# A transformer block on one core: the half tile of the output projection moves from behind the third tile of scores to behind the fourth

## Chip, core and metric

The kernel runs on one core of a Trainium2 chip. The metric is the device time of one execution in microseconds; of several runs the median is given. A core has four compute engines with a queue each: TensorE (PE in the profile: matrix products into PSUM), ScalarE (ACT), VectorE (DVE) and GpSimd (POOL). SyncE (SP) issues the transfers. Each engine works through its own list of instructions in order; between engines there are only semaphores.

## What is computed

One transformer block with modulation by a condition, over 4 batches of 512 tokens of 256 numbers:

```python
mod = silu(c) @ W_mod + b_mod
sh_msa, sc_msa, g_msa, sh_mlp, sc_mlp, g_mlp = split(mod, 6)
x = x + g_msa * attention(layernorm(x) * (1 + sc_msa) + sh_msa, W_qkv, W_out, b_out)   # 16 heads of 64
x = x + g_mlp * (gelu((layernorm(x) * (1 + sc_mlp) + sh_mlp) @ W1 + b1) @ W2 + b2)
```

Attention takes the softmax over the 512 keys of each head, without a mask; its output (1024 wide: 16 heads of 64) times `W_out` (1024 x 256) is the output projection.

## The kernel before

**Split operands.** Every product is made from f16 halves: an operand is held as a high part and the rest as a low part, and `split_product` (L1039) issues three matmuls (high by high, high by low, low by high) where one would do.

**Pairs.** The attention runs over 32 pairs of heads (4 batches of 8 pairs), numbered j = 0 to 31, then three turns more that only drain. The function `pair(j, m)` exists once for each engine and gives the order of its work, written out by hand; m is j modulo 6. For one pair each of the 4 tiles of 128 queries gives scores of 128 x (2 heads x 512 keys). The steps of a tile go round the engines: TensorE makes the scores (`score`, L1156); VectorE takes the negated row maximum (`row_max`, L877); ScalarE the exponentials in place in PSUM with their sums (`exps`, L623, two instructions); VectorE the reciprocals (`reciprocals`, L883); ScalarE the high half of the probabilities (`high_half`, L633, two instructions); VectorE the low half (`low_half`, L891, two instructions); SyncE turns both halves by DMA transposes (L345). Three buffers in PSUM hold scores, so the fourth tile of a pair takes the buffer of the first and must wait for its low half (`lo_made`, L1152). The same turn of the loop projects k and q of the next pair (`project`, copied out of PSUM by VectorE in `k_part` L867 and `q_part` L872), v of this pair (`project_v`, L1097, copied by ScalarE in `v_part`, L648), and the products of probabilities and v of pair j-2 (`values`, L1114, in quarters 0 to 3 of the keys). GpSimd splits the copies of v, k, q and of finished outputs into halves (L443 and L445, L483 and L485).

**One PSUM buffer for four guests.** `ps_proj` is written in turn by the projection of k, the half tile of the output projection, the projection of q, and the projection of v. Each must wait until the one before it has been copied out.

**The half tile.** In the pairs 16 to 31 each turn also makes one half tile of the output projection for batches 0 and 1: `early_chunk(j)` is j - 16, and `early_out` (L1228) accumulates 4 pairs of heads, 12 matmuls of 256 columns, in `ps_proj`. ScalarE copies it out in `read_early` (L650, the instruction is on L656) and raises `early_read`. GpSimd adds two halves and the bias every second pair (`add_early`, L488).

**TensorE's order in a pair** (L1160 to L1223): scores 0, scores 1, k of j+1, scores 2, the half tile (waits for `k_copied`), values 0 and 1, q of j+1 (waits for `early_read`), scores 3, values 2 and 3, v of j (waits for `q_copied`). **ScalarE's order** (L662 to L681): exps 0, the copy of finished outputs (L642), high half 0, exps 1, `read_early`, exps 2, high halves 1 and 2, exps 3, `v_part`, high half 3. **VectorE's order** (L896 to L922): row maximum 0, low half 3 of the pair before, k copy, reciprocals 0, row maxima 1 and 2, low half 0, reciprocals 1, q copy, reciprocals 2, row maximum 3, low halves 1 and 2, reciprocals 3.

After the pairs the rest of the output projection and the feed-forward part run batch by batch.

Of the kernel before, what the change touches and what calls it, by code (L numbers as in the profile page):

```python
# [41 lines left out]
def dit_block_kernel(nc, x, cond, W_mod, b_mod, W_qkv, W_out, b_out, W1, b1, W2, b2, out):  # L42
# [18 lines left out]
    with ExitStack() as ctx:  # L61
# [3 lines left out]
        def sem(name):  # L65
            return ctx.enter_context(nc.semaphore(name))
# [157 lines left out]
        early_read = sem("early_read")  # L224
# [4 lines left out]
        k_made, k_copied, k_hi_ready, k_ready = (sem(n) for n in ("k_made", "k_copied", "k_hi_ready", "k_ready"))  # L229
        q_made, q_copied, q_hi_ready, q_ready = (sem(n) for n in ("q_made", "q_copied", "q_hi_ready", "q_ready"))  # L230
        v_made, v_copied, v_hi_ready, v_ready = (sem(n) for n in ("v_made", "v_copied", "v_hi_ready", "v_ready"))
# [44 lines left out]
        def ln_part(j):  # L276

            b, c = LN_PARTS[j]
            return DC * (b - 1) + c
# [4 lines left out]
        def early_chunk(j):  # L284

            n = j - EARLY_FIRST
            return n if 0 <= n < 2 * QT * EARLY_BATCHES else None
# [5 lines left out]
        def slot(m, qt):  # L293

            return (QT * m + qt) % 3

        def exists(j, back=0, ahead=0):

            return not isinstance(j, int) or 0 <= j - back + ahead < NP
# [277 lines left out]
        def _(act):  # L577
# [40 lines left out]
            def exps(p, m, qt):  # L618

                act.wait_ge(max_ready, QT * p + qt + 1)  # L620
                made = ps_scores[slot(m, qt)]
                for h in range(2):
                    e = nc.scalar.activation(made[:, h, :], made[:, h, :], ACT.Exp, bias=neg_max[:, qt, h:h + 1],  # L623
                                             accum_out=sums[:, m % 2, qt, h:h + 1])
                e.then_inc(probs_ready, 1)
# [11 lines left out]
            def copy_outputs(p):  # L637

                act.wait_ge(vals_made, p + 1)
                if exists(p, back=1):  # L640
                    act.wait_ge(o_lo_ready, p)
                nc.scalar.activation(o_f32, ps_vals[:, :], ACT.Copy).then_inc(o_copied, 1)  # L642

            def v_part(p):
                act.wait_ge(v_made, p + 1)
                if exists(p, back=1):
                    act.wait_ge(v_ready, p)
                nc.scalar.activation(v_f32, ps_proj[:, :], ACT.Copy, scale=1 / WS).then_inc(v_copied, 1)  # L648

            def read_early(n):  # L650

                b, tile = n // (2 * QT), n // 2 % QT
                act.wait_ge(early_made, n + 1)
                if n % 2 == 1 and n > 1:
                    act.wait_ge(early_ready, n // 2)
                nc.scalar.activation(attn_early[b][:, tile, :] if n % 2 == 0 else attn_part, ps_proj[:, 0:D], ACT.Copy,  # L656
                                     scale=1 / WS).then_inc(early_read, 1)
# [4 lines left out]
            def pair(j, m):  # L662
                early = isinstance(j, int) and j < FIRST
                if exists(j):
                    exps(j, m, 0)
                if exists(j, back=3):
                    copy_outputs(j - 3)
                if exists(j):
                    high_half(j, m, 0)
                if early and j in LN_PARTS:  # L670
                    modulate(j)
                if exists(j):
                    exps(j, m, 1)
                    if early_chunk(j) is not None:
                        read_early(early_chunk(j))
                    exps(j, m, 2)
                    high_half(j, m, 1)
                    high_half(j, m, 2)
                    exps(j, m, 3)
                    v_part(j)  # L680
                    high_half(j, m, 3)  # L681

# [355 lines left out]
        def _(pe):  # L1038
# [12 lines left out]
            def columns(g, to):  # L1051

                for k in range(4):
                    col = (6 * g + k) * P
                    for c in range(CC):
                        ins = nc.tensor.matmul(to[:, k * B:(k + 1) * B], wmod_raw[:, c, col:col + P], silu_c[:, c, :],
                                               start=(c == 0), stop=(c == CC - 1))
                ins.then_inc(mod_made, 1)
# [101 lines left out]
            def pair(j, m):  # L1160
                u = m % 2
                early = isinstance(j, int) and j < FIRST
                if exists(j):
                    score(j, m, 0)
                    score(j, m, 1)
                if exists(j, ahead=1):

                    if exists(j, back=1):
                        pe.wait_ge(v_copied, j)
                    else:  # L1170
                        pe.wait_ge(k_ready, 1)
                    if early and j < PAIRS:

                        pe.wait_ge(wqkv_lo_ready, min(j + 1, PAIRS - 1))
                    if early and j in (PAIRS - 1, 2 * PAIRS - 1, FIRST - 1):

                        pe.wait_ge(xnT_lo_ready, DC * (B - 1) if j == FIRST - 1 else DC * (j // PAIRS + 1))
                    project(1, j + 1, k_made)
                if exists(j):
                    score(j, m, 2)  # L1180
                if early and j == 0:
                    pe.wait_ge(wmod_loaded[1], 16)
                    pe.wait_ge(q_ready, 1)
                    gate_products()
                if early and j in LN_PARTS:
                    b, c = LN_PARTS[j]
                    pe.wait_ge(xn_ready, b)
                    pe.wait_ge(k_copied, j + 1)
                    turn_layernorm(b, c, ps_proj[:, :])
                if early_chunk(j) is not None:  # L1190
                    pe.wait_ge(*((k_copied, j + 1) if exists(j, ahead=1) else (v_copied, j)))
                    early_out(early_chunk(j))
                if exists(j, back=2):
                    for qt in range(QT):
                        pe.wait_ge(hi_turned[qt], 16 * (j - 1))
                        pe.wait_ge(lo_turned[qt], 16 * (j - 1))
                    pe.wait_ge(v_ready, j - 1)
                    if exists(j, back=3):
                        pe.wait_ge(o_copied, j - 2)
                    else:  # L1200
                        pe.wait_ge(modT_ready, 2)
                    values(0, u)
                    values(1, u)
                if exists(j, ahead=1):
                    if early and j in LN_PARTS:
                        pe.wait_ge(mod1_ready, ln_part(j) + 1)
                    elif early_chunk(j) is not None:
                        pe.wait_ge(early_read, early_chunk(j) + 1)
                    else:
                        pe.wait_ge(k_copied, j + 1)  # L1210
                    project(0, j + 1, q_made)
                if exists(j):
                    score(j, m, 3)
                if early and j == 1:
                    pe.wait_ge(gates_read, 1)
                    columns(1, ps_vals)
                if exists(j, back=2):
                    pe.wait_ge(v_ready, j if exists(j) else NP)
                    values(2, u)
                    values(3, u)  # L1220
                if exists(j):
                    pe.wait_ge(*((q_copied, j + 1) if exists(j, ahead=1) else (early_read, early_chunk(j) + 1)))
                    project_v(j, u, v_made)  # L1223
                if j == NP:
                    attn_out(2, 0)
                    attn_out(2, 1)

            def early_out(n):  # L1228

                b, tile = n // (2 * QT), n // 2 % QT  # L1230
                if n == 0:
                    pe.wait_ge(wrest_ready, 4)
                if n % (2 * QT) == 0:
                    pe.wait_ge(o_lo_ready, PAIRS * (b + 1))
                tok = slice(tile * P, (tile + 1) * P)
                for i in range(PAIRS // 2):
                    h = PAIRS // 2 * (n % 2) + i
                    ins = split_product(ps_proj[:, 0:D], o_hi[:, b, h, tok], o_lo[:, b, h, tok], wout_hi[:, h, :],
                                        wout_lo[:, h, :], i == 0, i == PAIRS // 2 - 1)
                ins.then_inc(early_made, 1)  # L1240
# [95 lines left out]
```

## Time and profile before

| | us |
|---|---|
| median of 3 runs | 552.74 |
| the runs | 548.58, 552.74, 555.31 |
| the profiled execution | 554.47 |
| its span in the profile | 552.5 |

| engine | busy us | share of the span | instructions |
|---|---|---|---|
| TensorE, matmuls | 483.0 | 87% | 3375 |
| VectorE | 464.9 | 84% | 821 |
| ScalarE | 428.1 | 77% | 943 |
| GpSimd | 343.2 | 62% | 386 |

The span is the stretch that the profile covers, from the first instruction to the last; the execution's own time is about 2 us longer. Busy time of TensorE counts pipelined matmuls with modelled ends, so its share is no measure of how near it is to its limit. In a row of the timeline stand the start and the duration in us, the engine, the line, the operation and its tiles; "x6" means that six were merged, and a bracket gives the idle time of the engine before the row and what ended it. "PEld" is TensorE's loading of weights. A wait of the table of waits is named by the instruction that waited, then what it waited for.

### The profile page before, as it was taken

The numbers are of one execution on the slowest core, as the hardware profiler recorded it, in microseconds if no ns is written. First come the engines' busy times: TensorE is split into PE (matmuls) and PEld (weight loads), VectorE is DVE, ScalarE is ACT, GpSimd is POOL, SyncE is SP. The second block draws the span as 40 slices with busy tenths as digits, with TensorE's granted clock in tenths as the row PEclk, the third lists the DMA queues.
The fourth block names the chain that finished last, engine by engine and source line by source line (L and its number), as shares of the span: only waits on it lengthen the run. The fifth ranks groups of instructions, "written<-read, shape, count | busy, mean of one in ns | idle before, by whom it ended". The sixth has DMA issues, their size and how long they took to land.

```text
span 552.5 us, 10023 instructions
## 1 busy us (share of the span) xinstructions
PE 483.0 (87%) x3375; PEld 245.2 (44%) x3375; DVE 464.9 (84%) x821; ACT 428.1 (77%) x943; POOL 343.2 (62%) x386
## 2 busy tenths in 40 slices
PE   5779898878798998998999999989987979999997
PEld 4224343333233343443444444444433637586756
DVE  6798999999999999989999989999896687736742
ACT  3387999989799999999899999998997164605560
POOL 1679798973679997769788795747555394020200
PEclk9987999999989999999999999999998899999999
DMA  8999999998979999898999999998998910001001
GB/s 250 365 175 187 205 189 178 173 176 165 174 124 190 180 165 173 169 170 167 162 174 170 155 185 162 160 161 167 170 169 185 233 43 8 32 1 39 20 19 39
DMA packets 285538, 83.27 MB, mean 151 GB/s; under 512 B 273440, under 2 KB 283436, under 8 KB 285488
## 3 DMA queue, kind: packets, MB, share of 16 engines
q1 hardware_dynamic: 285488, 82.64, 79.0%
q8 instruction: 27, 0.44, 0.3%
q14 instruction: 23, 0.19, 0.1%
HBM read 13.39 MB, written 2.11 MB: 28 GB/s over the span
## 4 chain that ended last, share of the span: by engine, by line
PE 35%; DVE 29%; issue 12%; ACT 10%; POOL 10%; DMA 2%; SPq 2%; DVEq 0%; POOLq 0%; ACTq 0%
DVE gates L891 17%; PE ps_scores L1156 6%; PE ps_vals L1114 5%; ACT r L633 5%; DVE neg_max L877 4%; PE ps_proj L1041 4%; POOL r L445 4%; PE ps_proj L1043 3%; PE ps_proj L1042 3%; PE ps_scores L1043 3%; PE ps_scores L1041 3%; PE ps_scores L1042 3%; ACT ps_scores L623 2%; POOL v_lo L445 2%; POOL r L443 2%
## 5 line engine op out<-in xcount | busy, mean ns | idle before, releaser
L623 ACT ACTIVATE ps_scores<-ps_scores,neg_max 128x512 f32<-128x512 f32 x256 | 171.3, 676 | 13.4 <-DVE neg_max L877 13.4
L891 DVE SCALAR_TENSOR_TENSOR gates<-ps_scores,recip,r 128x512 f16<-128x512 f32 x256 | 176.7, 743 | 5.0 <-ACT r L633 4.8
L633 ACT ACTIVATE r<-ps_scores,recip 128x512 f16<-128x512 f32 x256 | 159.8, 704 | 20.9 <-DVE recip L883 20.1
L877 DVE TENSOR_REDUCE neg_max<-ps_scores 128x2 f32<-128x1024 f32 x128 | 152.7, 1213 | 7.8 <-PE ps_scores L1156 7.6
L1156 PE MATMUL ps_scores<-r 64*128 64x512 f16 x768 | 105.4, 385 | 50.3 <-DVE gates L891 40.7
L1114 PE MATMUL ps_vals<-r,v_hi 128*64 128x512 f16 x512 | 90.6, 393 | 4.1 <-ACT r L642 2.4
L1156 PEld LDWEIGHTS ps_scores<-r 64*128 64x128 f16 x768 | 29.3, 94 | 116.9 <-DVE gates L891 73.9
L445 POOL TENSOR_TENSOR r<-r 128x512 f16<-128x512 f32 x62 | 71.8, 1158 | 5.0
L443 POOL CAST v_hi<-r 128x512 f16<-128x512 f32 x32 | 19.6, 611 | 60.6 <-PE ps_vals L1114 60.2
L623 ACT ACTIVATION_READ_ACCUMULATOR ps_scores<-ps_scores,neg_max 128x1 f32 x256 | 56.6, 221 | 0.0
L443 POOL CAST r<-r 128x512 f16<-128x512 f32 x62 | 37.9, 612 | 25.3 <-DVE r L872 19.6
L1114 PE MATMUL ps_vals<-r,v_lo 128*64 128x512 f16 x256 | 50.2, 387 | 0.0
L1114 PEld LDWEIGHTS ps_vals<-r,v_hi 128*64 128x64 f16 x512 | 29.7, 111 | 45.9 <-issue 17.7
L1041 PE MATMUL ps_proj<-xnT_hi,wqkv 128*128 128x512 f16 x124 | 48.0, 387 | 0.0
L1042 PE MATMUL ps_proj<-xnT_lo,wqkv 128*128 128x512 f16 x124 | 47.1, 380 | 0.0
L1043 PE MATMUL ps_proj<-xnT_hi,wqkv 128*128 128x512 f16 x124 | 47.0, 379 | 0.0
L485 POOL TENSOR_TENSOR r<-r 128x512 f16<-128x512 f32 x32 | 37.5, 1172 | 2.6
L445 POOL TENSOR_TENSOR v_lo<-r,v_hi 128x512 f16<-128x512 f32 x32 | 37.0, 1156 | 2.6
L552 POOL TENSOR_TENSOR r<-gates,r 128x256 f32<-128x256 f32 x3 | 2.2, 728 | 55.6 <-DVE r L980 55.6
L1041 PE MATMUL ps_proj<-wqkv,xnT_hi 128*128 128x256 f16 x128 | 36.3, 284 | 0.0
L1043 PE MATMUL ps_proj<-wqkv,xnT_lo 128*128 128x256 f16 x128 | 36.1, 282 | 0.0
L1042 PE MATMUL ps_proj<-wqkv,xnT_hi 128*128 128x256 f16 x128 | 36.1, 282 | 0.0
(149 smaller groups left out, 930.1 us busy)
## 6 DMA issues: line engine op xcount, KB each, us to landing
r<-in_L_cond_W_qkv_dram SPq DMA_DIRECT2D x2, 1152.0 KB, 11.1
r<-in_x_dram SPq DMA_DIRECT2D x4, 512.0 KB, 4.4
r<-in_L_cond_W_dram SPq DMA_DIRECT2D x2, 1024.0 KB, 15.0
r<-r SPq DMA_TRANSPOSE x128, 3.4
r<-gates SPq DMA_TRANSPOSE x128, 3.4
out_dram<-wqkv SPq DMA_DIRECT2D x8, 256.0 KB, 2.1
wqkv<-in_x_dram SPq DMA_DIRECT2D x1, 1536.0 KB, 7.2
r<-in_L_cond_W_mod_dram SPq DMA_DIRECT2D x1, 1024.0 KB, 7.6
```

The costliest lines, as they stand in the source:

```text
L443: nc.gpsimd.tensor_copy(hi, made).then_inc(hi_ready, 1)
L445: nc.gpsimd.tensor_tensor(lo, made, hi, ALU.subtract).then_inc(ready, 1)
L485: nc.gpsimd.tensor_tensor(o_lo_of[:, n, :], o_f32, o_hi_of[:, n, :], ALU.subtract).then_inc(o_lo_ready, 1)
L623: e = nc.scalar.activation(made[:, h, :], made[:, h, :], ACT.Exp, bias=neg_max[:, qt, h:h + 1], accum_out=sums[:, m % 2, qt, h:h + 1])
L633: ins = nc.scalar.activation(probs_hi[:, qt, h, :], ps_scores[slot(m, qt)][:, h, :], ACT.Copy, scale=recip[:, qt, h:h + 1])
L877: nc.vector.tensor_reduce(neg_max[:, qt, :], ps_scores[slot(m, qt)][:, :, :], AX.X, ALU.max, negate=True).then_inc(max_ready, 1)
L891: ins = nc.vector.scalar_tensor_tensor(out=probs_lo[:, qt, h, :], in0=ps_scores[slot(m, qt)][:, h, :], scalar=recip[:, qt, h:h + 1], in1=p ...
L1041: nc.tensor.matmul(out, w_hi, m_hi, start=first, stop=False)
L1042: nc.tensor.matmul(out, w_hi, m_lo, start=False, stop=False)
L1043: return nc.tensor.matmul(out, w_lo, m_hi, start=False, stop=last)
L1114: ins = nc.tensor.matmul(ps_vals[DH * h:DH * (h + 1), :], v[:, k, u, DH * h:DH * (h + 1)], p[:, u, h, k, :], start=(k == 0 and i == 0), st ...
L1156: ins = nc.tensor.matmul(ps_scores[slot(m, qt)][:, h, :], q[rows, u, qt * P:(qt + 1) * P], k[rows, u, :], start=(i == 0), stop=(i == 2))
```

## The change

ScalarE's call of `read_early` moves from behind exps 1 to behind exps 3, just ahead of `v_part`. TensorE's call of `early_out` moves from behind scores 2 to behind scores 3, between the projection of q and values 2 and 3; it now waits for `q_copied`. The projection of q waits for `k_copied`, and the projection of v waits for `early_read`. Nothing is added or removed: the same instructions run in another order.

```diff
                 if exists(j):
                     exps(j, m, 1)
-                    if early_chunk(j) is not None:
-                        read_early(early_chunk(j))
                     exps(j, m, 2)
                     high_half(j, m, 1)
                     high_half(j, m, 2)
                     exps(j, m, 3)
+                    if early_chunk(j) is not None:
+                        read_early(early_chunk(j))
                     v_part(j)
                     high_half(j, m, 3)
...
-                if early_chunk(j) is not None:
-                    pe.wait_ge(*((k_copied, j + 1) if exists(j, ahead=1) else (v_copied, j)))
-                    early_out(early_chunk(j))
                 if exists(j, back=2):
                     ...
                     values(0, u)
                     values(1, u)
                 if exists(j, ahead=1):
                     if early and j in LN_PARTS:
                         pe.wait_ge(mod1_ready, ln_part(j) + 1)
-                    elif early_chunk(j) is not None:
-                        pe.wait_ge(early_read, early_chunk(j) + 1)
                     else:
                         pe.wait_ge(k_copied, j + 1)
                     project(0, j + 1, q_made)
                 if exists(j):
                     score(j, m, 3)
...
+                if early_chunk(j) is not None:
+                    pe.wait_ge(*((q_copied, j + 1) if exists(j, ahead=1) else (v_copied, j)))
+                    early_out(early_chunk(j))
                 if exists(j, back=2):
                     pe.wait_ge(v_ready, j if exists(j) else NP)
                     values(2, u)
                     values(3, u)
                 if exists(j):
-                    pe.wait_ge(*((q_copied, j + 1) if exists(j, ahead=1) else (early_read, early_chunk(j) + 1)))
+                    pe.wait_ge(*((q_copied, j + 1) if early_chunk(j) is None else (early_read, early_chunk(j) + 1)))
                     project_v(j, u, v_made)
```

## Rows read from the trace of the kernel before

**Rows 1.** The page: busy time and instructions by engine (part 1), one group (part 5)

```profile
PE 483.0 (87%) x3375; PEld 245.2 (44%) x3375; DVE 464.9 (84%) x821; ACT 428.1 (77%) x943; POOL 343.2 (62%) x386
...
L445 POOL TENSOR_TENSOR r<-r 128x512 f16<-128x512 f32 x62 | 71.8, 1158 | 5.0
```

**Rows 2.** Busy time by engine in a stretch, then PEclk, DMA share, GB/s

```profile
250.00:300.00 50.00, 46.07 (x336) 21.12 (x332) 45.41 (x72) 45.89 (x107) 40.63 (x48) 1.00 0.92 166
```

**Rows 3.** The waits of 226 to 430 us: total us, times, longest

```profile
DVE r L872 <- PE ps_proj L1043: 12.6, 15, 0.8
...
PE ps_scores L1156 <- POOL r L445: 4.8, 7, 0.7
```

**Rows 4.** Timeline (start us, duration us): ScalarE's copy of v, pairs 15 and 30

```profile
221.10 0.68 ACT L648 ACTIVATE r<-ps_proj 128x512 f32<-128x512 f32 x1
...
410.69 0.60 ACT L648 ACTIVATE r<-ps_proj 128x512 f32<-128x512 f32 x1
```

**Rows 5.** Timeline of pair 26, ScalarE

```profile
349.94 0.66 ACT L623 ACTIVATE ps_scores<-ps_scores,neg_max 128x512 f32<-128x512 f32 x1 [0.37 <-DVE neg_max L877]
...
353.09 0.66 ACT L623 ACTIVATE ps_scores<-ps_scores,neg_max 128x512 f32<-128x512 f32 x1
...
354.41 0.40 ACT L656 ACTIVATE r<-ps_proj 128x256 f32<-128x256 f32 x1
...
354.68 0.69 ACT L623 ACTIVATE ps_scores<-ps_scores,neg_max 128x512 f32<-128x512 f32 x1
...
356.00 2.46 ACT L633 ACTIVATE r<-ps_scores,recip 128x512 f16<-128x512 f32 x4
...
358.39 0.66 ACT L623 ACTIVATE ps_scores<-ps_scores,neg_max 128x512 f32<-128x512 f32 x1
...
359.96 0.60 ACT L648 ACTIVATE r<-ps_proj 128x512 f32<-128x512 f32 x1
```

**Rows 6.** Timeline of pair 26, TensorE

```profile
347.82 1.47 PE L1156 MATMUL ps_scores<-r 64*128 64x512 f16 x12 [0.69 <-POOL r L445]
...
351.28 0.82 PE L1156 MATMUL ps_scores<-r 64*128 64x512 f16 x6 [0.59 <-DVE gates L891]
...
352.04 0.28 PE L1041 MATMUL ps_proj<-wout_hi,r 128*128 128x256 f16 x1
...
353.45 0.41 PE L1114 MATMUL ps_vals<-r,v_hi 128*64 128x512 f16 x2
...
354.87 0.39 PE L1041 MATMUL ps_proj<-xnT_hi,wqkv 128*128 128x512 f16 x1
...
356.27 0.82 PE L1156 MATMUL ps_scores<-r 64*128 64x512 f16 x6
...
357.02 0.41 PE L1114 MATMUL ps_vals<-r,v_hi 128*64 128x512 f16 x2
...
358.44 0.28 PE L1041 MATMUL ps_proj<-wqkv,xnT_hi 128*128 128x256 f16 x1
...
359.86 0.82 PE L1156 MATMUL ps_scores<-r 64*128 64x512 f16 x6
```

**Rows 7.** Timeline of pair 26, VectorE

```profile
348.69 1.23 DVE L877 TENSOR_REDUCE neg_max<-ps_scores 128x2 f32<-128x1024 f32 x1 [0.41 <-PE ps_scores L1156]
...
354.06 1.40 DVE L891 SCALAR_TENSOR_TENSOR gates<-ps_scores,recip,r 128x512 f16<-128x512 f32 x2
...
356.38 0.69 DVE L872 TENSOR_SCALAR r<-ps_proj 128x512 f32<-128x512 f32 x1 [0.84 <-PE ps_proj L1043]
```

**Rows 8.** Timeline of pair 31, the last with a half tile

```profile
414.60 1.25 PE L1156 MATMUL ps_scores<-r 64*128 64x512 f16 x6 [1.99 <-DVE gates L891]
...
415.78 0.40 PE L1041 MATMUL ps_proj<-wout_hi,r 128*128 128x256 f16 x1
...
418.49 0.38 ACT L656 ACTIVATE r<-ps_proj 128x256 f32<-128x256 f32 x1 [1.07 <-PE ps_proj L1043]
```

## The prediction

> **What bounds the kernel now.** I read the busy shares of the page first: TensorE 87%, VectorE 84%, ScalarE 77% [rows 1]. No engine is full, so the pairs run round a loop of waits. The busy times of the stretch from 250 to 300 us say the same of the pairs that the change touches, and its granted clock is 1.00, TensorE's level of 2.4 GHz [rows 2]. Next the table of waits: VectorE waits 15 times for the last matmul of the projection of q, up to 0.84 us each, 12.6 us in all, and TensorE's first scores wait 7 times up to 0.7 us for GpSimd's split of q [rows 3]. That is the time the change aims at. Last the timeline, which gives the period and the loop.
>
> ScalarE's copy of v starts at 221.10 in pair 15 and at 410.69 in pair 30 [rows 4]. So 15 periods, all with a half tile, take 189.59 us, 12.64 us each. Pair 26 shows the loop. Counted from its first scores at 347.82, its steps start at:
>
> - TensorE [rows 6]: scores 2 at 3.46, half tile 4.22, values 5.63, q 7.05, scores 3 at 8.45, values 2 and 3 at 9.20, v 10.62, scores 0 of the next pair 12.04.
> - ScalarE [rows 5]: exps 0 at 2.12, exps 1 at 5.27, the read of the half tile 6.59, exps 2 at 6.86, high halves 1 and 2 at 8.18, exps 3 at 10.57, the copy of v 12.14.
> - VectorE [rows 7]: row maximum 0 at 0.87, low half 0 at 6.24, the copy of q 8.56.
>
> The pair takes 12.04 us. The one before it is longer, since its split of q is late and the scores at 347.82 waited 0.69 us for it [rows 6]; 12.64 is the mean of both kinds.
>
> What the reader is to see: the copy of v starts 0.10 us after the first scores of the next pair, which is as soon as the projection of v is done. ScalarE has no time to spare there, so a later projection of v delays ScalarE and TensorE at once.
>
> **The change, part by part.** Its instructions are the same before and after, so their durations cancel; no transfer moves. What changes is who stands behind whom.
>
> *The half tile leaves its early place.* Values 0 and 1 start where the half tile started, at 4.22, and q at 4.22 + 1.42 = 5.64, 1.41 earlier than now. Q no longer waits for ScalarE's read but for the copy of k, which was done before the half tile could start. VectorE's wait of 0.84 us goes: q is ready at 5.64 + 1.51 = 7.15 (1.51 is from q's start at 354.87 to its copy at 356.38 [rows 6, 7]), and VectorE is busy with low half 0 until 6.24 + 1.40 = 7.64. GpSimd's splits of v, of k and of q follow the values 0 and 1; each is a cast and a subtraction of 1.16 us [rows 1], the cast no longer than the subtraction by my bound. Three take at most 6.96 us and end by 5.64 + 6.96 = 12.6. So the wait of the first scores for the split of q goes too, if these scores come after 12.6.
>
> *Scores 3.* They follow q after 1.40 us, at 7.04, but need the buffer that low half 0 frees at 7.64. I take 7.70, 0.75 earlier than now.
>
> *The half tile in its new place.* It starts 0.75 us after scores 3 (as the values do now), at 8.45, and lasts 1.41. The copy of q, which it waits for, runs from about 7.7 to 8.4 and is no limit. Values 2 and 3 start at 9.86 and would let the projection of v start at 9.86 + 1.42 = 11.28. Today the guest of `ps_proj` ahead of v is q; after the change it is the half tile, and it must have been read.
>
> *The read in its new place.* ScalarE's list without the read between: exps 2 at 5.27 + 1.32 = 6.59, high halves 1 and 2 at 6.59 + 1.32 = 7.91, exps 3 at 7.91 + 2.39 = 10.30 (1.32 and 2.39 are the distances in [rows 5], the first from exps 1 to the read). Row maximum 3, which exps 3 needs, is there: 7.70 + 0.87 + 1.23 = 9.80 [rows 7]. The read starts at 10.30 + 1.32 = 11.62. From the read's start to the first matmul that waits for it the trace has 0.46 us (354.41 to 354.87 [rows 5, 6]). The projection of v starts at 12.08, 0.80 us after TensorE could. The next first scores come 1.42 later, at 13.50, and the copy of v at 13.60. ScalarE stands still between the end of the read, at 12.02, and 13.60. That is the new wait: the read stood in the middle of a list in which ScalarE had work behind it; now its next instruction is the copy of v, which needs a projection that may start only after the read.
>
> *Who waits for that.* Behind the copy of v stands high half 3, behind TensorE's waiting projection stand the first scores, and VectorE's row maximum 0 waits for these: its low halves 1 and 2 end at about 9.80 + 2.7 = 12.5, and it idles until 13.50 + 0.87. High half 3 starts at about 0.7 and ends at 1.9 of the next pair, in time for exps 0 at 2.12, so the loop closes at 13.50 and does not grow. The transposes start with the end of values 2 and 3, which moves by 0.66 us while the period grows by more, so SyncE's queue is no limit. The one unknown is whether waits at the new places cost what they cost at the old; I bound a period by 12.70 from below (TensorE's own sum with the read for nothing, 11.28 + 1.42) and by 13.9 from above (the high and exps distances each 0.1 longer, four of them).
>
> *The sum.* 15 periods of 13.50 are 202.50 us, against 189.59: 12.9 us more. Pair 31 has no next k and q. There the half tile runs today after a wait of 1.99 us, ScalarE waits 1.07 us for it at 418.49 and exps 2 stand behind [rows 8]. The move takes that wait away and adds the read ahead of v; I take these at 0, between -0.5 and +1.5. The tail after the pairs shifts as a whole. The profiled span of 552.5 becomes 565.4. The profiled execution lasted 554.47, the median of the runs is 552.74; added to the median, 12.9 gives 565.6, or 2.3% more.
>
> **The rivals.**
>
> *A. TensorE sets the period.* If ScalarE comes round sooner than I sum, TensorE's list is the floor: scores 3 at 7.70, then 0.75, 1.41, 1.42 and 1.42 make 12.70. Against the mean of 12.64 this is 15 x 0.06 = 0.9 us more, 553.6: no change. What it says is that the half tile, taken from a place ahead of q, returns to a place in which nothing covers it either, and that the gain of 0.75 at scores 3 and of the late split of q pays for it. For it speaks that both waits of [rows 3] go; against it that the read is issued behind exps 3, and 0.80 us separate the two times. It decides if the read starts by 10.8 instead of 11.62.
>
> *B. VectorE sets the period.* If the wait of 0.84 us were all that holds the loop, a period would be 12.64 - 0.84 = 11.80, and 15 of them 12.6 us less: 540.1, faster by 2.3%. It is the place named by the table of waits. It decides only if the first scores of the next pair are there by 11.0, and TensorE's strict order puts them at 12.70 at the earliest. I give it little.
>
> *C. TensorE's clock falls.* In pair 31 TensorE idles 1.99 us, and then the half tile takes from 415.78 to the read at 418.49, 2.71 us, where in pair 26 it takes 1.41 to the next start [rows 6, 8]: the lower level, 1.2 GHz. With a further wait of 0.80 us in each pair, the projection of v could run so too, 1.42 more in each pair: 15 x 1.42 = 21.3 on top, 587. Against it stands the stretch at a granted clock of 1.00 in which TensorE already waits 0.59 and 0.69 us in a pair [rows 2, 6].
> The Trainium skill ("TensorE: Matmul & The Clock Gate", Part 1 on the clock gate) says that the reduced clock is the default and only sustained activity lifts it, so idle gaps speak against this change. By that rule alone the case would be the likelier one; the trace agrees in pair 31, and in pair 26 gaps do not bring it.
>
> **How the numbers follow.** The likeliest case, with 0.66, is the read behind exps 3 as the last to come: 565.6, its own range 561 to 571 (13.2 to 13.9 a period). A has 0.26, B 0.03, C 0.05. The range that leaves out no more than 2 in 10 reaches down into A: 553 to 571. Faster or slower by over 2%, about what can be told from no change here, means under 541.7 or over 563.8. Of the first case some 0.56 lie over 563.8 and 0.10 below; with C that makes 0.61 slower, 0.36 within 2%, and 0.03 faster.
>
> **What would show it.** In the changed kernel's waits the projection of v waits for the read of the half tile some 16 times by 0.4 to 1.0 us, ScalarE's copy of v waits for the projection of v by about 1.6 us each time, and row maximum 0 waits for the scores. VectorE's wait for q is gone, the scores' wait for GpSimd too. The copy of v comes every 13.5 us, evenly in odd and even pairs. A period of 12.7 with no wait of the projection for the read is A; 11.8 is B; a granted clock well under 1.00 between 250 and 400 us is C. I am wrong if exps 3 start much before 10.3, or if the copy of q delays the half tile.

## The result and the profile after

The changed kernel takes 566.5 us in the median of 4 runs (564.31 to 568.16), against 552.6 before (the median of 4 runs; the first 3 of them had 552.74): a ratio of 1.0255, with an interval of 1.0181 to 1.0329. So it is slower; whether by a little more or a little less than 2% the interval leaves open. Its profiled execution lasted 565.58 us with a span of 563.6, 11.1 more than the span before.

The copy of v in pairs 15 and 30, in the timeline of the changed kernel (start, duration, engine; the bracket is the idle time before and what ended it):

```profile
219.81 0.68 ACT L648 ACTIVATE r<-ps_proj 128x512 f32<-128x512 f32 x1
...
421.60 0.60 ACT L648 ACTIVATE r<-ps_proj 128x512 f32<-128x512 f32 x1 [1.58 <-PE ps_proj L1043]
```

The 15 periods take 201.79 us, 13.45 each, where [rows 4] have 189.59: 12.2 us more. The stretch ahead of pair 16, whose code did not change, is 1.3 us shorter in this execution (219.81 against 221.10), and from the copy of v in pair 30 to the end it is 142.0 us against 141.8. So the whole loss lies in the 15 periods with a half tile.

The waits of the changed kernel from 226 to 440 us (total, times, longest), which answer to [rows 3]:

```profile
DVE neg_max L877 <- PE ps_scores L1156: 31.0, 31, 1.8
ACT r L648 <- PE ps_proj L1043: 26.1, 16, 2.4
...
PE ps_proj L1041 <- ACT r L656: 7.5, 11, 0.7
...
PE ps_proj L1041 <- ACT attn_first L656: 2.7, 4, 0.7
```

VectorE's wait for q and the scores' wait for GpSimd are gone from the list. In their place TensorE waits 15 times for the read of the half tile (the two rows on L656, for the two places it writes to), ScalarE 16 times for the projection of v, 1.6 us each, and VectorE's row maxima wait for scores.

Pair 26 of the changed kernel, TensorE:

```profile
354.23 1.47 PE L1156 MATMUL ps_scores<-r 64*128 64x512 f16 x12
...
357.69 0.82 PE L1156 MATMUL ps_scores<-r 64*128 64x512 f16 x6 [0.59 <-DVE gates L891]
...
358.44 0.41 PE L1114 MATMUL ps_vals<-r,v_hi 128*64 128x512 f16 x2
...
359.86 0.39 PE L1041 MATMUL ps_proj<-xnT_hi,wqkv 128*128 128x512 f16 x1
...
361.93 0.82 PE L1156 MATMUL ps_scores<-r 64*128 64x512 f16 x6 [0.60 <-DVE gates L891]
...
362.68 0.28 PE L1041 MATMUL ps_proj<-wout_hi,r 128*128 128x256 f16 x1
...
364.09 0.41 PE L1114 MATMUL ps_vals<-r,v_hi 128*64 128x512 f16 x2
...
366.26 0.28 PE L1041 MATMUL ps_proj<-wqkv,xnT_hi 128*128 128x256 f16 x1 [0.68 <-ACT r L656]
...
367.68 1.47 PE L1156 MATMUL ps_scores<-r 64*128 64x512 f16 x12
```

and its ScalarE and VectorE:

```profile
360.82 0.67 ACT L623 ACTIVATE ps_scores<-ps_scores,neg_max 128x512 f32<-128x512 f32 x1
...
362.14 2.45 ACT L633 ACTIVATE r<-ps_scores,recip 128x512 f16<-128x512 f32 x4
...
364.42 0.72 ACT L623 ACTIVATE ps_scores<-ps_scores,neg_max 128x512 f32<-128x512 f32 x1
...
365.75 0.46 ACT L656 ACTIVATE r<-ps_proj 128x256 f32<-128x256 f32 x1
...
367.78 0.60 ACT L648 ACTIVATE r<-ps_proj 128x512 f32<-128x512 f32 x1 [1.57 <-PE ps_proj L1043]
...
368.54 1.23 DVE L877 TENSOR_REDUCE neg_max<-ps_scores 128x2 f32<-128x1024 f32 x1 [1.82 <-PE ps_scores L1156]
```

Counted from 354.23, against the forecast in brackets: values 4.21 (4.22), q 5.63 (5.64), exps 2 at 6.59 (6.59), scores 3 at 7.70 (7.70), high halves 7.91 (7.91), half tile 8.45 (8.45), values 2 and 3 at 9.86 (9.86), exps 3 at 10.19 (10.30), the read 11.52 (11.62), v 12.03 (12.08), the next first scores 13.45 (13.50), the copy of v 13.55 (13.60).

### The profile page after: what moved, and what is told of

It is laid out like the page before. It is cut to its first block, busy times and chain, and to the rows that moved or that the text cites. A ratio compares the mean times of both kernels' runs of the same rounds, so it can differ in the third digit from the quotient of the medians.

```text
span 563.6 us, 10023 instructions
## 1 busy us (share of the span) xinstructions
PE 478.9 (85%) x3375; PEld 243.7 (43%) x3375; DVE 464.8 (82%) x821; ACT 426.5 (76%) x943; POOL 343.8 (61%) x386
## 4 chain that ended last, share of the span: by engine, by line
DVE 28%; ACT 27%; PE 26%; issue 11%; POOL 3%; DMA 2%; SPq 2%; DVEq 0%; ACTq 0%; POOLq 0%
DVE gates L891 14%; ACT ps_scores L623 13%; ACT r L633 11%; DVE neg_max L877 5%; PE ps_scores L1156 4%; DVE r L867 3%; PE ps_proj L1041 3%; PE ps_scores L1043 3%; PE ps_scores L1042 3%; PE ps_scores L1041 3%; PE ps_proj L1042 3%; PE ps_proj L1043 3%; DMA gates<-gate_store 1%; SPq L345 1%; ACT r L712 1%
## 5 line engine op out<-in xcount | busy, mean ns | idle before, releaser
L1156 PE MATMUL ps_scores<-r 64*128 64x512 f16 x768 | 103.1, 382 | 54.6 <-DVE gates L891 49.9
L1114 PE MATMUL ps_vals<-r,v_hi 128*64 128x512 f16 x512 | 89.3, 388 | 4.6 <-ACT r L642 2.4
L623 ACT ACTIVATION_READ_ACCUMULATOR ps_scores<-ps_scores,neg_max 128x1 f32 x256 | 58.6, 229 | 0.0
L1041 PE MATMUL ps_proj<-wqkv,xnT_hi 128*128 128x256 f16 x128 | 35.7, 279 | 10.3 <-ACT r L656 7.5
L648 ACT ACTIVATE r<-ps_proj 128x512 f32<-128x512 f32 x32 | 20.3, 634 | 27.7 <-PE ps_proj L1043 27.7
```

The costliest lines, as they stand in the source:

```text
L1041: nc.tensor.matmul(out, w_hi, m_hi, start=first, stop=False)
L1114: ins = nc.tensor.matmul(ps_vals[DH * h:DH * (h + 1), :], v[:, k, u, DH * h:DH * (h + 1)], p[:, u, h, k, :], start=(k == 0 and i == 0), st ...
L1156: ins = nc.tensor.matmul(ps_scores[slot(m, qt)][:, h, :], q[rows, u, qt * P:(qt + 1) * P], k[rows, u, :], start=(i == 0), stop=(i == 2))
```

## Experiments

The periods below are taken from the copy of v in pairs 15 and 30, as above; each is read from one profiled execution. Within one kernel periods of one kind repeat within 0.02 us, while whole runs vary by several microseconds: the copy of v in pair 15 alone comes between 216.90 and 222.60 us.

### 1. The read one step earlier

```diff
                     high_half(j, m, 2)
-                    exps(j, m, 3)
                     if early_chunk(j) is not None:
                         read_early(early_chunk(j))
+                    exps(j, m, 3)
                     v_part(j)
```

> The changed kernel with ScalarE's read of the half tile one step earlier, between high half 2 and exps 3; TensorE's order stays as changed. Theory 1 (the read behind exps 3 holds the projection of v): the read starts near 10.2 us after the pair's first scores, the projection of v no longer waits for it, TensorE's own list sets a period of 12.70 us instead of 13.45, about 11 us less, 553 to 555 us. Theory 2 (the half tile's new place on TensorE costs the time): the period stays at 13.45 and the time near 566. Theory 3 (VectorE's wait for q was the bound): the period falls to 11.8 and the time to about 540.

Measured: 553.98 us, ratio to the kernel before 1.001 (0.9972 to 1.0048), and in its timeline:

```profile
221.12 0.68 ACT L648 ACTIVATE r<-ps_proj 128x512 f32<-128x512 f32 x1
...
358.22 0.45 ACT L656 ACTIVATE r<-ps_proj 128x256 f32<-128x256 f32 x1
...
359.31 0.28 PE L1041 MATMUL ps_proj<-wqkv,xnT_hi 128*128 128x256 f16 x1
...
360.72 1.47 PE L1156 MATMUL ps_scores<-r 64*128 64x512 f16 x12
...
411.62 0.60 ACT L648 ACTIVATE r<-ps_proj 128x512 f32<-128x512 f32 x1 [0.82 <-PE ps_proj L1043]
```

(411.62 - 221.12) / 15 = 12.70. The projection of v now stands without a wait, 1.09 us after the start of the read. One swap on ScalarE takes back all of the loss but 0.06 us a period, with TensorE's order as changed. Theory 2 and theory 3 fall: the new place of the half tile on TensorE costs next to nothing against the kernel before, and it gains nothing either.

### 2. The read on another engine

Shortened; the comments are not in the code:

```diff
-                    if early_chunk(j) is not None:          # ScalarE, ahead of v_part
-                        read_early(early_chunk(j))
...
                     row_max(j, m, 3)                        # VectorE
+                    if early_chunk(j) is not None:
+                        read_early(early_chunk(j))          # tensor_scalar(..., ps_proj[:, 0:D], 1 / WS, None, ALU.mult)
```

> The changed kernel with the read of the half tile made by VectorE behind its row maximum 3 instead of by ScalarE. Theory 1: the read comes at about 9.9 us of the pair, when the half tile is done, and the period is TensorE's 12.70, 553 to 555 us; VectorE pays 0.4 us of its idle time of 1.8. Theory 2: 13.45, about 566. A further way: VectorE gets too full, its low halves 1 and 2 and so the reciprocals 3 come 0.4 later, still ahead of high half 3, so nothing.

Measured: 552.8 us, ratio 0.9991 (0.9963 to 1.0018). The copy of v in pairs 15 and 30:

```profile
220.30 0.68 ACT L648 ACTIVATE r<-ps_proj 128x512 f32<-128x512 f32 x1
...
410.80 0.60 ACT L648 ACTIVATE r<-ps_proj 128x512 f32<-128x512 f32 x1 [1.10 <-PE ps_proj L1052]
```

12.70 again. Whoever reads the half tile in time brings the period to the same floor, so that floor is not ScalarE's.

### 3. A longer read, in both orders

In `read_early` one copy of 256 columns becomes four of 64:

```diff
-                nc.scalar.activation(dst, ps_proj[:, 0:D], ACT.Copy, scale=1 / WS).then_inc(early_read, 1)
+                for i in range(4):
+                    ins = nc.scalar.activation(dst[:, i * w:(i + 1) * w], ps_proj[:, i * w:(i + 1) * w], ACT.Copy,
+                                               scale=1 / WS)
+                ins.then_inc(early_read, 1)
```

> The changed kernel with the read of the half tile in four instructions of 64 columns instead of one of 256, which makes it end some 0.3 us later. Theory 1: the read is on the loop, so each of 15 periods grows by the full 0.3, to 13.7 or 13.8, 4 to 6 us in all. If the read had slack, the period stays at 13.45.

> The kernel before with the same longer read. There the values 0 and 1 cover the read on TensorE and ScalarE has a wait of 0.54 us behind it, so theory 1 expects no change: 12.64 us a period. If any ScalarE time costs in either order, the period grows by 0.3 here too.

The timeline of the changed kernel with the longer read:

```profile
218.84 0.68 ACT L648 ACTIVATE r<-ps_proj 128x512 f32<-128x512 f32 x1
...
366.45 0.64 ACT L659 ACTIVATE r<-ps_proj 128x64 f32<-128x64 f32 x4
...
367.15 0.28 PE L1045 MATMUL ps_proj<-wqkv,xnT_hi 128*128 128x256 f16 x1 [0.85 <-ACT r L659]
...
423.15 0.60 ACT L648 ACTIVATE r<-ps_proj 128x512 f32<-128x512 f32 x1 [1.58 <-PE ps_proj L1047]
```

and of the kernel before with it:

```profile
221.76 0.68 ACT L648 ACTIVATE r<-ps_proj 128x512 f32<-128x512 f32 x1
...
354.96 0.41 PE L1118 MATMUL ps_vals<-r,v_hi 128*64 128x512 f16 x2
...
355.91 0.58 ACT L659 ACTIVATE r<-ps_proj 128x64 f32<-128x64 f32 x4
...
356.55 0.39 PE L1045 MATMUL ps_proj<-xnT_hi,wqkv 128*128 128x512 f16 x1
...
361.64 0.60 ACT L648 ACTIVATE r<-ps_proj 128x512 f32<-128x512 f32 x1
...
374.39 0.60 ACT L648 ACTIVATE r<-ps_proj 128x512 f32<-128x512 f32 x1
...
412.70 0.60 ACT L648 ACTIVATE r<-ps_proj 128x512 f32<-128x512 f32 x1
```

The dose was smaller than I had meant: 0.64 against 0.46 us, so 0.18, not 0.3. In the changed kernel the period grows by 0.17, to 204.31 / 15 = 13.62: the full slope, as for an instruction on the loop. The four pieces last 0.18 longer in the kernel before as well (0.58 against 0.40), and there I had expected nothing: the mean period grows to 190.94 / 15 = 12.73, by 0.09. Q starts 1.59 us after the values there, where it started 1.42 after them in [rows 6]. So in the kernel before the read and TensorE's values end together (354.81 and 354.87, [rows 5, 6]); the read has no slack, although no wait for it stands high in the list.

The 0.09 is a mean of two kinds of period. The copy of v in pair 27 of the kernel before:

```profile
372.54 0.60 ACT L648 ACTIVATE r<-ps_proj 128x512 f32<-128x512 f32 x1
```

It comes 12.58 us after that of pair 26 (359.96, [rows 5]), and so does each that ends in an odd pair. Those that end in an even pair, whose first scores wait for GpSimd, take 12.78 or 12.79; only the first, into pair 16, takes 12.04. With the longer read the 12.58 become 12.75 or 12.76 (361.64 to 374.39): nearly the full dose. The 12.78 do not move, and the waits from 226 to 426 us show where the dose went:

```profile
DVE r L876 <- PE ps_proj L1047: 15.2, 15, 1.0
...
PE ps_scores L1160 <- POOL r L445: 3.5, 7, 0.5
```

VectorE waits 1.0 us for the later q instead of 0.84, in periods of both kinds; in the even ones the first scores' wait for GpSimd shrinks from 0.7 to 0.5 us and takes the dose up. The single times of these two kernels, 565.78 and 555.24 us, are too coarse for such differences.

### 4. The half tile one step later on TensorE

```diff
                 if exists(j, back=2):
                     pe.wait_ge(v_ready, j if exists(j) else NP)
                     values(2, u)
                     values(3, u)
+                if early_chunk(j) is not None:
+                    pe.wait_ge(*((q_copied, j + 1) if exists(j, ahead=1) else (v_copied, j)))
+                    early_out(early_chunk(j))
```

(and it is taken out ahead of the values).

> The changed kernel with TensorE's half tile one step later, behind values 2 and 3, so that it ends at about 11.3 us of the pair instead of 9.9. Theory 1: the read starts at 11.5 in any case, so the period stays at 13.45. Theory 2 (its place on TensorE counts): the period grows, by up to 1.4 us.

Measured:

```profile
220.36 0.68 ACT L648 ACTIVATE r<-ps_proj 128x512 f32<-128x512 f32 x1
...
364.53 0.28 PE L1041 MATMUL ps_proj<-wout_hi,r 128*128 128x256 f16 x1
...
366.18 0.46 ACT L656 ACTIVATE r<-ps_proj 128x256 f32<-128x256 f32 x1
...
421.98 0.60 ACT L648 ACTIVATE r<-ps_proj 128x512 f32<-128x512 f32 x1 [1.58 <-PE ps_proj L1043]
```

201.62 / 15 = 13.44. The half tile comes 1.4 us later and nothing moves, since the read behind exps 3 is what the projection of v waits for. The one time is 564.22 us.

### 5. The late split of q, in the kernel before

GpSimd's order in odd pairs: the split of k ahead of the split of v.

```diff
+                k_first = exists(j, back=3) and exists(j, ahead=1) and u == 1
+                if k_first:
+                    split_k(j + 1, 1 - u)
                 if exists(j, back=1):
                     split_v(j - 1, 1 - u)
                 if exists(j, ahead=1):
-                    split_k(j + 1, 1 - u)
+                    if not k_first:
+                        split_k(j + 1, 1 - u)
                     split_q(j + 1, 1 - u)
```

> The kernel before, with GpSimd's split of k moved ahead of its split of v in the odd pairs from 3 on, where the split of v waits for the values 0 and 1. If the late split of q is worth what it shows, the wait of 0.7 us of the first scores in odd pairs goes and the period falls from 12.64 to between 12.0 and 12.4: 5 to 10 us less, 543 to 548. If VectorE's wait of 0.84 us for q holds the loop in both kinds of pairs, the period stays near 12.6: no change.

Measured: 554.73 us, ratio 1.0033 (1.0004 to 1.0062). Its waits from 226 to 426 us, and the copy of v in pairs 15 and 30:

```profile
DVE r L876 <- PE ps_proj L1047: 12.6, 15, 0.8
```

```profile
222.60 0.68 ACT L652 ACTIVATE r<-ps_proj 128x512 f32<-128x512 f32 x1
...
410.77 0.60 ACT L652 ACTIVATE r<-ps_proj 128x512 f32<-128x512 f32 x1
```

The wait for GpSimd is gone and the mean period only falls to 188.17 / 15 = 12.54, by 0.09. It is again a mean of two kinds: the periods of 12.78 become 12.58, and those of 12.58 stay. So a wait of 0.7 us bought 0.20 in every second period. VectorE's wait for q is where it was, 12.6 us in 15 times, and every period from pair 16 on is now the 12.58 that experiment 3 lengthened by making q later. So q is what holds these periods; which steps lead from its copy round to the next pair's q is not shown, and no run takes VectorE's wait for q away without moving the half tile. The whole time does not show the gain and is a little longer, by 0.3%: the edit acts on all odd pairs from 3 on, and in this execution the copy of v in pair 15 already comes 1.5 us later than in [rows 4].

### 6. Filling TensorE's own waits

With the read early, TensorE's list of 12.70 still holds two waits for VectorE's low halves, 0.59 us ahead of scores 2 and 0.60 ahead of scores 3. Three kernels build on experiment 1. The first puts values 2 into the second wait, in all pairs with a half tile, and leaves them out ahead of values 3:

```diff
+                if early_chunk(j) is not None:
+                    pe.wait_ge(v_ready, j)
+                    values(2, u)
                 if exists(j):
                     score(j, m, 3)
```

> As e1_read_before_exps3, and in the pairs with a half tile TensorE makes values 2 ahead of scores 3, into its wait for low half 0. Theory 1 with TensorE's list as the floor: even pairs 12.1 us, odd pairs (values 2 wait for GpSimd's split of v) 12.75, mean 12.4, about 549 us. Theory 2: well above, 13 us a pair or more.

Measured: 552.09 us, ratio 0.998 (0.9937 to 1.0022), 187.31 / 15 = 12.49 a period, 12.86 in odd and 12.15 in even pairs. The whole time is not to be told from the kernel before, where about 549 us were expected. In an odd pair values 2 wait for GpSimd's split of v (the row of POOL is its first half):

```profile
216.90 0.68 ACT L648 ACTIVATE r<-ps_proj 128x512 f32<-128x512 f32 x1
...
359.90 0.61 POOL L443 CAST v_hi<-r 128x512 f16<-128x512 f32 x1 [5.99 <-PE ps_vals L1114]
...
361.80 0.41 PE L1114 MATMUL ps_vals<-r,v_hi 128*64 128x512 f16 x2 [0.64 <-POOL v_lo L445]
...
404.21 0.60 ACT L648 ACTIVATE r<-ps_proj 128x512 f32<-128x512 f32 x1 [0.28 <-PE ps_proj L1043]
```

The second does it in even pairs alone (`and u == 0` in the condition):

> As e3_values2_before_scores3, but values 2 ahead of scores 3 in even pairs only, where its v is ready; odd pairs as in e1_read_before_exps3. Theory 1 (TensorE's list, with its waits for VectorE's low halves, is the bound once the read is early): even pairs 12.15 us as measured in e3, odd pairs 12.70 as in e1, mean 12.43 against 12.64 before, 3 us less over 15 periods, 0.5 per cent. If one kind of pair borrows from the other, 12.5 as in e3 and no difference that can be told.

Measured: 550.75 us, ratio 0.9927 (0.99 to 0.9955), 186.17 / 15 = 12.41 a period, where 12.43 was expected: 12.16 and 12.70 in turn.

The third fills both waits in all pairs with a half tile. It keeps values 2 ahead of scores 3 and adds the following; values 0 and the copy of the outputs are left out where they stood (the comments are not in the code):

```diff
+                if early_chunk(j) is not None:
+                    first_values(j, u)          # the waits of values 0, then values(0, u)
                 if exists(j):
                     score(j, m, 2)
...
+                if early_chunk(j) is not None:  # ScalarE
+                    copy_outputs(j - 3)
                 if exists(j):
                     exps(j, m, 0)
```

> As e3_values2_before_scores3, and in the pairs with a half tile values 0 stand ahead of scores 2, in TensorE's wait for low half 3, for which ScalarE copies the finished outputs ahead of exps 0. Theory 1: TensorE then waits 0.6 us less ahead of scores 2, the split of v comes 0.7 us earlier, so values 2 are free in odd pairs too, and every period is 12.1 to 12.2 us: 7 us less than before, 545 to 547. If VectorE or ScalarE is the bound by then, 12.4 to 12.6 and 550 or more.

Measured: 547.75 us, ratio 0.9886 (0.9852 to 0.992):

```profile
219.18 0.67 ACT L648 ACTIVATE r<-ps_proj 128x512 f32<-128x512 f32 x1
...
358.61 0.61 POOL L443 CAST v_hi<-r 128x512 f16<-128x512 f32 x1 [5.40 <-PE ps_vals L1117]
...
360.51 0.41 PE L1117 MATMUL ps_vals<-r,v_hi 128*64 128x512 f16 x2 [0.64 <-POOL v_lo L445]
...
402.26 0.60 ACT L648 ACTIVATE r<-ps_proj 128x512 f32<-128x512 f32 x1 [0.24 <-PE ps_proj L1046]
```

183.08 / 15 = 12.21 a period, 6.5 us less than before over the 15, and the whole is 1.1% faster than the kernel before. Even pairs take 12.10 us and odd ones 12.33, where 12.1 to 12.2 was expected of both. The step that failed is that an earlier split of v would leave values 2 free in odd pairs: they still wait 0.64 us. The split does come earlier, 5.30 us after the pair's first scores (358.61 and 353.31) against 5.84 in the first of these kernels (359.90 and 354.06). But values 2 follow q, and q comes half a microsecond earlier too, so both ends of the wait moved together.

## Why the prediction was right, and where it was off

**What bounds the kernel before.** The period of 12.64, with VectorE's wait of 0.84 us for q in it, stands as the mean of the 15; without the first, of 12.04, it is 12.68. Two readings in it were off. The step "Q no longer waits for ScalarE's read" took that read for what holds q. Experiment 3 shows a tie: read and values end within 0.06 us of one another, and a later read costs its delay in every second period. And rival A let "the gain of 0.75 at scores 3 and of the late split of q" pay for the half tile's return. Experiment 5 removes the late split alone and gains 0.09 us a period, and experiment 3 makes q later and lengthens the periods in which GpSimd is not waited for. So it is the earlier q that pays for the half tile's return; the late split alone was good for 0.09.

**The half tile leaves its early place.** Right: q is 1.41 us earlier, both waits of [rows 3] are gone, and scores 3 stand 0.75 us earlier, held by low half 0. The gain was real and was spent behind it.

**The half tile in its new place.** Right: 8.45, values at 9.86. Experiment 4 shows that it has 1.4 us of slack there as long as the read is late.

**The read in its new place.** The mechanism is shown from three sides: an earlier read (experiment 1) and a read by another engine (experiment 2) both give 12.70, a longer read (experiment 3) is paid in full. Of the terms, exps 3 were put 0.11 late: 10.30 for 10.19, the distance from the high halves being 2.28 and not 2.39. The 2.39 of [rows 5] was no distance of ScalarE's own; in the kernel before exps 3, at 358.39, had to wait for row maximum 3, which ends at 358.36:

```profile
357.13 1.23 DVE L877 TENSOR_REDUCE neg_max<-ps_scores 128x2 f32<-128x1024 f32 x1
```

After the change that row maximum is done before exps 3 need it, as the prediction itself had worked out. And the step from the read to the projection was 0.51 instead of 0.46, since the read lasts 0.46 us in its new place and 0.40 in the old. Together a period was put at 13.50 and is 13.45: 0.7 us over 15 of the 12.9 that I summed, against 12.2 measured.

**Who waits for that.** ScalarE's wait was forecast at 1.6 us and is 1.57; VectorE's row maximum 0 waits 1.82, against 1.87 by the forecast's own numbers (12.5 to 13.50 + 0.87).

**Pair 31** was taken at 0. The step from the copy of v in pair 30 to that in pair 31 was 14.16 and is 14.29. TensorE's wait of 1.99 us ahead of scores 2 is still there, at 424.95; it is for low half 3 of the pair before and has nothing to do with the half tile.

**The rivals.** A is what the kernel does once the read is early, at the number forecast: 12.70. The question of A against the first case was where the read would start; A needed it by 10.8, it starts at 11.52 in the changed kernel, and at 10.20 in experiment 1 (358.22, with first scores at 348.02). B fell: with the wait for q gone VectorE waits for the scores, 1.82 us in each pair; its own work is not the limit. C did not come in these periods. The stretch from 250 to 300 us of the changed kernel, to be held against [rows 2]:

```profile
250.00:300.00 50.00, 43.02 (x316) 20.02 (x317) 43.23 (x70) 43.23 (x103) 37.90 (x45) 1.00 0.91 155
```

The granted clock stays at 1.00, the level of 2.4 GHz, with three waits of TensorE of 0.59, 0.60 and 0.68 us in each pair. The stretches from 300 to 425 us show 1.00 too. The Trainium skill ("TensorE: Matmul & The Clock Gate", Part 1) has the reduced clock as the default state, which activity releases. The trace of the kernel before agrees at pair 31: after the idle 1.99 us the granted clock is 0.71 from 414 to 416 us and 0.62 from 416 to 419. But gaps of 0.68 us, and of 0.85 us in experiment 3, left the clock alone at 1.00, so the prediction's "By that rule alone the case would be the likelier one" drew more from the page than these gaps bear out.

**Faster or slower.** The median forecast was 565.6, measured 566.5. That they agree within 1 us is in part luck: the medians differ by 13.9 us where the two profiled spans differ by 11.1, and the changed kernel's own runs spread over 4 us. What bears the forecast out is the period. The chances were 0.61 for slower by over 2% and 0.36 for within; the ratio of 1.0255 lies above, its interval holds 2%.

## What to carry to other kernels

A PSUM buffer with several guests chains engines: moving a guest moves its read too, and the read counts from the end of whatever stands ahead of it in its engine's list, not from when its data are ready. Lay the reader ahead of the long operations that do not need the buffer, and check for each engine that something useful stands behind every wait. A forecast of such a move can be made from one pair's rows: go round the loop once with each engine's own distances, take the latest of the arrivals at every meeting point, and compare the sum with the floor of each single list, since the floor tells what mending the wait will bring. Before a distance is taken over, see whether it holds a wait that the move takes away, as the 2.39 us did; and where periods alternate, look at each kind, since a mean hides what an edit does to one of them.

## What I had not expected

Dividing ScalarE's copy of 256 columns into four of 64 made it only 0.18 us longer (0.46 to 0.64, and 0.40 to 0.58), where I had reckoned with 0.3. And a wait that the profile shows 7 times at up to 0.7 us, the first scores' wait for the split of q, was worth 0.20 us in each of those 7 periods when taken away alone, 0.09 in the mean.
